# Rows gathered straight into the residual, D added eight tiles later, chunk-parity columns and a scan of six products

**Profile.** How to read it: one execution, slowest core, us unless ns; L and a number is a source line. 1 busy time by engine, 2 the same in 40 slices (tenths; PEclk the granted TensorE clock), 3 DMA queues, 4 the chain that set the end, 5 groups by cost and what they waited for, 6 DMA issues and landing times.

```text
span 633.0 us, 9862 instructions
## 1 busy us (share of the span) xinstructions
PE 592.1 (94%) x3320; PEld 512.3 (81%) x3320; DVE 448.3 (71%) x882; ACT 240.0 (38%) x417; POOL 163.0 (26%) x168
## 2 busy tenths in 40 slices
PE   6779898898988999869999999999999999999996
PEld 4557687787877888758998898899889988988985
DVE  3786787978869853367777767776876777677764
ACT  3133554544435432023344234343433442443342
POOL 6665767677766200010000000000000000000000
PEclk9789999999999999889999999999999999999999
DMA  6132221212212001001002002001020020020002
GB/s 184 41 120 97 89 75 38 66 33 83 83 34 66 0 33 67 1 1 34 16 19 68 33 0 66 33 25 42 33 66 11 22 66 33 0 66 33 21 13 69
DMA packets 18291, 29.77 MB, mean 47 GB/s; under 512 B 2784, under 2 KB 13664, under 8 KB 18272
## 3 DMA queue, kind: packets, MB, share of 16 engines
q1 hardware_dynamic: 15200, 21.14, 10.2%
q0 software_dynamic: 3072, 8.39, 4.4%
HBM read 16.94 MB, written 12.58 MB: 47 GB/s over the span
## 4 chain that ended last, share of the span: by engine, by line
PE 70%; DVE 12%; POOL 7%; issue 6%; ACT 2%; DMA 1%; POOLq 0%; DVEq 0%; ACTq 0%
PE up_ps L578 28%; PE st_ps L593 14%; PE xt_ps L384 8%; DVE xn L854 6%; PE up_ps L363 5%; PE xt_ps L373 4%; PE xt_ps L363 3%; POOL stage L309 3%; PE st_ps L363 3%; POOL rstd L319 3%; DVE bn L843 2%; PE st_ps L521 2%; PE up_ps L393 1%; DVE vT L875 1%; POOL idx_t L306 1%
## 5 line engine op out<-in xcount | busy, mean ns | idle before, releaser
L578 PE MATMUL up_ps<-xT,w_ff 128*128 128x512 f32 x768 | 191.3, 393 | 0.0
L578 PEld LDWEIGHTS up_ps<-xT,w_ff 128*128 128x128 f32 x768 | 138.9, 188 | 25.8
L785 ACT ACTIVATE work<-up_ps 128x512 f32<-128x512 f32 x96 | 57.6, 600 | 175.8 <-PE up_ps L578 175.8
L1061 DVE TENSOR_TENSOR work<-up_ps,work 128x512 f32<-128x512 f32 x96 | 66.2, 689 | 70.4 <-ACT work L785 70.4
L593 PEld LDWEIGHTS st_ps<-w_ff,hT 128*128 128x128 f32 x768 | 97.9, 188 | 4.0
L593 PE MATMUL st_ps<-w_ff,hT 128*128 128x256 f32 x768 | 100.4, 280 | 0.0
L363 PE MATMUL up_ps<-xT,w 128*128 128x512 f32 x384 | 97.3, 403 | 0.6 <-DVE xT L861 0.6
L317 POOL TENSOR_SCALAR var_eps<-mv 128x4 f32<-128x4 f32 x32 | 8.7, 273 | 326.9 <-DVE mv L833 326.1
L363 PEld LDWEIGHTS up_ps<-xT,w 128*128 128x128 f32 x384 | 72.3, 191 | 17.3 <-issue 1.0
L309 POOL DMA_INDIRECT stage<-table,idx_t x64 | 71.1, 1111 | 27.4 <-issue 13.7
L1053 DVE TENSOR_TENSOR hT<-work,hT 128x512 fp32r<-128x512 f32 x96 | 65.7, 684 | 2.1 <-ACT hT L792 0.6
(11 more groups left out here) (106 smaller groups left out, 637.9 us busy)
## 6 DMA issues: line engine op xcount, KB each, us to landing
out<-hres SPq DMA_DIRECT2D x16, 512.0 KB, 2.9
bv_dram<-bv SPq DMA_DIRECT2D x8, 512.0 KB, 3.0
s_in<-bv_dram SPq DMA_DIRECT2D x8, 512.0 KB, 4.3
stage<-table,idx_t POOLq DMA_INDIRECT x64, 2.9
hres<-w_gate SPq DMA_DIRECT2D x1, 768.0 KB, 4.5
hres<-w_up SPq DMA_DIRECT2D x1, 768.0 KB, 6.1
raw<-w_down SPq DMA_DIRECT2D x1, 768.0 KB, 7.8
raw<-a_t SPq DMA_DIRECT2D x1, 256.0 KB, 2.8
```

Of the source, the lines that this page charges most:

```text
L578: mm = pe.matmul(up_ps[:, 2 * (m % 2) + side, :], w_gu[:, ws, k, c:c + P], xT[:, rs, k, :], start=n == 0, stop=n == KD * len(parts) - 1)
L785: act.activation(silu[:, m % 2, :], up_ps[:, 2 * (m % 2), :], ACT.Silu, scale=SCALE).then_inc(silu_set, 1)
L1061: dve.tensor_tensor(hid[:, m % 2, :], up_ps[:, 2 * (m % 2) + 1, :], silu[:, m % 2, :], ALU.mult).then_inc(hid_set, 1)
```

**Starting point.**

| quantity | value |
|---|---|
| time, median of 3 (lowest to highest) | 638.73 us (635.53 to 640.57) |
| profiled execution, span | 633.0 us |
| PE, PEld, DVE busy | 592.1, 512.3, 448.3 us |
| ACT, POOL busy | 240.0, 163.0 us |
| 0 to 50 us: PE, DVE, POOL busy | 34.97, 31.15, 32.29 us |
| 50 to 235 us: PE, DVE, POOL busy | 172.57, 146.62, 109.99 us |
| 235 to 275 us: PE, DVE busy | 35.27, 15.68 us |
| 275 to 633 us: PE, DVE busy | 349.29, 254.89 us |

**Reference program.**

```python
h = take(table, x)                                   # rows of 256 values
n = layernorm(h)
u = gelu(n @ Wu.T + bu) * sigmoid(n @ Wg.T + bg)
uB = u @ Bm.T
s_t = s_(t-1) @ A.T + uB_t                           # along the sequence, s_0 = 0
h = h + s_t @ Cm.T + D
n = layernorm(h)
h = h + (silu(n @ (wg/127).T) * (n @ (wu/127).T)) @ (wd/127).T
```

**Patch.** Rows are gathered straight into `hres`, three tiles ahead, and statistics and normalisation read them there. D is added in place by GpSimd, one group at a time, eight tiles later. The index tensor is laid out for this on the host, so that GpSimd's copy of four indices is gone. Columns of a tile are ordered by chunk parity, then chunk pair, then sequence, so that both halves of a tile are contiguous in the scan. Pairs of chunks replace the groups of four: one product closes the pairs, four with strides 1, 2, 4 and 8 link them, and one spreads the starts. The product A^48 is gone. In the first tile each group has its own semaphore, its normalisation is moved ahead of other work on VectorE, and one of the three mixed weights is formed later. The output is stored as [step, partition, group, value], and the host puts it in order.

```diff
-INNER = 4
+INNER = 2
 OUTER = CHUNKS // INNER
 LAST = OUTER - 1
-STRIDES = (1, 2, 4)
+STRIDES = (1, 2, 4, 8)
+HALF = BATCH * OUTER
 FF_PARTS = 6
+D_LAG = 8
 HI, LO = 0, 1
 SCALE = 1.0 / 127.0
...
-        ends_i = s_end.rearrange("p k (bq i) -> p k i bq", i=INNER)
-        sT_i = sT.rearrange("p s k (bq i) -> p s k i bq", i=INNER)
-        start_i = start.rearrange("p k (bq i) -> p k i bq", i=INNER)
-
-        start_q = start.rearrange("p k (b q i) -> p k i q b", q=OUTER, i=INNER)[:, :, 0]
+        ends_i = s_end.rearrange("p k (i c) -> p k i c", i=INNER)
+        sT_i = sT.rearrange("p s k (i c) -> p s k i c", i=INNER)
+        start_i = start.rearrange("p k (i c) -> p k i c", i=INNER)
         m64 = xn[:, 0:2, :]
-        group_end = xn[:, 2, :].rearrange("p (k bq) -> p k bq", k=KD)
-        group_end_q = xn[:, 2, :].rearrange("p (k b q) -> p k q b", k=KD, q=OUTER)
+        group_end = xn[:, 2:4, :]
         silu = work[:, 0:2, :]
         hid = work[:, 2:4, :]
...
                                pattern=[[-1, P]], channel_multiplier=1).then_inc(ident_set, 1)
             pool.wait_ge(ld_idx, 16)
-            def gather(j, p):
-
-                pool.tensor_copy(idx_t[:, p, :], idx[:, :, j]).then_inc(idx_set, 1)
-                wait_alone(pool, idx_set, j + 1)
-                for g in range(GROUPS):
+            def gather(j, semaphores, first=0, end=GROUPS):
+
+                for g in range(first, end):
                     pool.indirect_dma_start(
-                        out=stage[:, p, g, :], out_offset=None, in_=table,
-                        in_offset=bass.IndirectOffsetOnAxis(ap=idx_t[:, p, g:g + 1], axis=0),
-                    ).then_inc(gathered[p], 16)
+                        out=hres[:, j * GROUPS + g, :], out_offset=None, in_=table,
+                        in_offset=bass.IndirectOffsetOnAxis(ap=idx[:, j, g:g + 1], axis=0),
+                    ).then_inc(semaphores[g], 16)
             def rstd_of(n):
                 pool.wait_ge(eps_set, n + 1)
                 pool.tensor_tensor(rstd[:, :], var_eps[:, :], neg_half[:, :], ALU.pow).then_inc(rstd_set, 1)
-            gather(0, 0)
-            gather(1, 1)
+            gather(0, first_rows)
+            gather(1, [gathered[1]] * GROUPS, 0, 2)
+            rstd_of(0)
+            gather(1, [gathered[1]] * GROUPS, 2, 4)
+            pool.sem_inc(rows_in, 1)
+            gather(2, [gathered[0]] * GROUPS)
+
+            def tile_in(j):
+
+                if j > 0:
+                    rstd_of(j)
+                if j + 1 < STEPS:
+                    pool.wait_ge(gathered[(j + 1) % 2], ((j + 2) // 2) * GROUPS * 16)
+                    pool.sem_inc(rows_in, 1)
+                if j + 3 == STEPS - 3:
+                    pool.wait_ge(fflo_set, 2)
+                if j + 3 < STEPS:
+                    gather(j + 3, [gathered[(j + 1) % 2]] * GROUPS)
+
+            def add_d(j):
+
+                if j % 2 == 0:
+                    pool.wait_ge(y_added, j + 2)
+                else:
+                    pool.wait_ge(xn_set, j + 1)
+                for g in range(GROUPS):
+                    rows = hres[:, j * GROUPS + g, :]
+                    pool.tensor_tensor(rows, rows, d_row[:, :], ALU.add).then_inc(d_added, 1)
+
             pool.wait_ge(ld_small, 48)
-
-            def tile_in(j, p, n_before, more):
-
-                pool.wait_ge(gathered[p], (n_before + 1) * GROUPS * 16)
-                pool.sem_inc(rows_in, 1)
-                rstd_of(j)
-                pool.tensor_tensor(tiles(j), stage[:, p, :, :],
-                                   d_row[:, None, :].to_broadcast([P, GROUPS, DIM]), ALU.add).then_inc(hres_set, 1)
-                if more:
-                    pool.wait_ge(xn_set, j + 1)
-                    pool.wait_ge(hres_set, j + 1)
-                    gather(j + 2, p)
-
-            def tiles_in(i, more=True):
-                tile_in(2 * i, 0, i, more)
-                tile_in(2 * i + 1, 1, i, more)
...
+            for j in range(STEPS):
+                tile_in(j)
+                if j >= D_LAG:
...
             def boundary(bank, matrix, state, cols, count):
-                pe.wait_ge(start_set, count)
+                if count:
+                    pe.wait_ge(start_set, count)
                 for m in range(KD):
                     for k in range(KD):
                         mm = pe.matmul(bank[:, m * cols:(m + 1) * cols], matrix[:, k, m * P:(m + 1) * P],
                                        state(k), start=k == 0, stop=k == KD - 1)
                 mm.then_inc(bst_done, 1)
-            def inner(i):
-                boundary(st_ps[:, 0], m16, lambda k: start_i[:, k, i, :], BATCH * OUTER, i)
-
             def outer(n):
-                stride = STRIDES[n]
-                boundary(st_ps[:, 0], powers_of_a[6 + n][0], lambda k: group_end_q[:, k, 0:LAST - stride, :],
-                         BATCH * (LAST - stride), INNER + n)
-
-            small(up_ps[:, 2, :], powers_of_a[5][1], m16).then_inc(m48_done, 1)
-            inner(1)
+                cols = BATCH * (LAST - STRIDES[n])
+                pe.wait_ge(pow_set, 2 * (n + 4) + 1)
+                boundary(st_ps[:, 0], powers_of_a[5 + n][0], lambda k: group_end[:, k, 0:cols], cols, n + 1)
+
+            pe.wait_ge(send_set, 2)
+            boundary(st_ps[:, 0], m16, lambda k: ends_i[:, k, 0, :], HALF, 0)
             power(6, up_ps[:, 0])
-            inner(2)
+            outer(0)
             power_plain(6, up_ps[:, 1])
-            inner(3)
+            outer(1)
             power(7, up_ps[:, 3])
-            for n in range(len(STRIDES)):
-                outer(n)
+            outer(2)
+            outer(3)
             pe.wait_ge(zero_set, 1)
             pe.wait_ge(early_set, 1)
-
-            pe.wait_ge(m48_set, 1)
-            for bank, matrix in ((xt_ps[:, 0], m16), (xt_ps[:, 1], powers_of_a[5][0]), (st_ps[:, 0], m48)):
-                boundary(bank, matrix, lambda k: start_i[:, k, 0, :], BATCH * OUTER, INNER + len(STRIDES))
+            boundary(xt_ps[:, 0], m16, lambda k: start_i[:, k, 0, :], HALF, len(STRIDES) + 1)
             def true_states(ps, state):
...
             def norm_stats(n):
-                if isinstance(n, int) and n < 2:
-                    dve.wait_ge(gathered[n], GROUPS * 16)
-                else:
+                if not (isinstance(n, int) and n == 0):
                     wait_alone(dve, rows_in, n + 1)
                 for g in range(GROUPS):
-                    last = dve.bn_stats(bn[:, g, :], stage[:, n % 2, g, :])
+                    if isinstance(n, int) and n == 0:
+                        dve.wait_ge(first_rows[g], 16)
+                    last = dve.bn_stats(bn[:, g, :], hres[:, n * GROUPS + g, :])
                 last.then_inc(bn_set, 1)
                 mean_variance(n)
-            def norm_apply(n, src):
+            def norm_apply(n, first_row):
                 dve.wait_ge(rstd_set, n + 1)
                 if not (isinstance(n, int) and n == 0):
                     dve.wait_ge(xt_done, 2 * n)
                 for g in range(GROUPS):
-                    rows = stage[:, n % 2, g, :] if src is stage else hres[:, (n - STEPS) * GROUPS + g, :]
-                    last = dve.tensor_scalar(xn[:, g, :], rows, mv[:, g, 0:1], rstd[:, g:g + 1],
+                    last = dve.tensor_scalar(xn[:, g, :], hres[:, first_row * GROUPS + g, :], mv[:, g, 0:1], rstd[:, g:g + 1],
                                              ALU.subtract, ALU.mult)
                 last.then_inc(xn_set, 1)
...
+            norm_apply(0, 0)
+            power_out(0, 1, st_ps[:, 1])
             w_lo(4, bt, raw[:, 4])
-            power_out(0, 1, st_ps[:, 1])
-            mix_lo(0, abt)
-            norm_apply(0, stage)
-            mix_lo(1, cbt)
-            mix_lo(2, cat)
+            mix_lo(0, abt, up_ps[:, 2])
...
-            dve.memset(start_q[:, :, 0, :], 0.0).then_inc(zero_set, 1)
+            dve.memset(start_i[:, :, 0, 0:BATCH], 0.0).then_inc(zero_set, 1)
             dve.wait_ge(send_set, 2)
-            dve.tensor_copy(start_i[:, :, 1, :], ends_i[:, :, 0, :]).then_inc(start_set, 1)
-            dve.wait_ge(m48_done, 1)
-            dve.tensor_copy(m48, up_ps[:, 2, :].rearrange("p (k n) -> p k n", k=KD)).then_inc(m48_set, 1)
-
-            def boundary(dst, bank, own, count):
+
+            def boundary(dst, bank, own, cols, count):
                 dve.wait_ge(bst_done, count)
-                dve.tensor_tensor(dst, bank[:, 0:KD * BATCH * OUTER].rearrange("p (k c) -> p k c", k=KD), own,
+                dve.tensor_tensor(dst, bank[:, 0:KD * cols].rearrange("p (k c) -> p k c", k=KD), own,
                                   ALU.add).then_inc(start_set, 1)
-            boundary(start_i[:, :, 2, :], st_ps[:, 0], ends_i[:, :, 1, :], 1)
+            boundary(group_end, st_ps[:, 0], ends_i[:, :, 1, :], HALF, 1)
             power_out(6, 0, up_ps[:, 0])
-            boundary(start_i[:, :, 3, :], st_ps[:, 0], ends_i[:, :, 2, :], 2)
```

(103 more changed lines are left out.)

**After the run.** Faster: a run takes 3.6% less time than it did.

The changed kernel took 615.12 us (median of 4, 613.82 to 615.54) where the kernel before took 637.13 us (635.45 to 640.57) on the same chip: a ratio of 0.9639, 95% interval 0.9604 to 0.9674, or 22.0 us less. The profiled executions have spans of 633.0 and 613.0 us, which is 20.0 us. In the new kernel GpSimd's adds of D follow the gathers of its loop from tile eight on, and those of the last eight tiles follow the loop.

A forecast was written before the change was run, and what follows sets the result against it. TensorE was taken to set the pace, stopping in phase one where normalised rows come late. Savings of 9 (steady part), 4 (start) and 4.5 us (scan) sum to 17.5, so 638.7 falls to 621 us, range 612 to 630.

The forecast's parts named there:

- the main term: Phase one, steady stretch: moving GpSimd's D addition away from VectorE's normalisation takes back 9 of TensorE's 10.8 us of waits.
- the late adds cannot meet a normalisation: Phase one: D additions after the gathers, with next tile's rstd behind them, never run beside a normalisation; supports the 9 us.
- Start: First tile: normalisation of tile 0 moved ahead and no longer beside the add, so first transposes come 4 us earlier.
- Scan: Chunk scan, first product to outputs: six products instead of nine take it from 23.4 to about 19 us, 4.5 us less.
- The forecast way to the other side: From tile eight, stretched gathers make GpSimd's rstd 3 to 4 us late eight times, giving 648 us; slower by over 1%: 0.04.

**Why the prediction was right, and where one of its terms was not.**

The forecast was 621 us with a range of 612 to 630, and faster by over 1%; the kernel took 615.12 us against 637.13. It was right on the direction and on the main cause and 4.5 us too cautious in the gain (17.5 us, from 9 in the steady part of phase one, 4 at the start and 4.5 in the scan). One term, the scan's, rested on the wrong reason. And one step of the main term did not hold to the end: that the late adds cannot meet a normalisation.

**The main cause is that GpSimd's addition of D no longer runs beside VectorE's normalisation, in 13 of 16 tiles of phase one.** Both engines read SBUF then, and the one that starts second waits. Before, the add began 0.05 us ahead (147.70 and 147.75 us), lasted 2.37 us, and the normalisation of one tile, four pieces of 256 columns, took 3.45 us instead of 1.4 (the prediction called the four pieces four tiles; the cost for each normalisation is the same); TensorE waited 10.8 us in six waits for it. Two runs show the cost from both sides. Moving the add behind the normalisation in the kernel before, and nothing else, gave 627.45 us beside 636.19. In the changed kernel, putting adds of that size back beside the normalisation gave 628.82 us, where the same kernel with no adds at all took 613.77; the steady part of phase one grew from 169.32 to 179.97 us, of which TensorE's waits for the normalised rows are 6.3 us. The rest of that run's 15 us is in part another thing: its first add also delays tile one's gathers, and its first states came 6.5 us later. The GPSIMD Engine Reference of the Trainium skill (Key points) says that GpSimd shares its SBUF interfaces with VectorE and that they contend where VectorE is in a 2-port mode or has two SBUF inputs. The trace agrees: normalisations and `vT` subtractions (these with two SBUF inputs) are stretched beside an add, by 2.0 and 1.35 us, and an operation with one input in PSUM is not (1.27 us for two beside the adds of the last tiles).

**Steady part, predicted 9 us, measured 11.3.** The prediction counted only TensorE's waits for the normalised rows, 10.8 us, and took 2 us off for adds that meet other work. Of the 11.3 us, 8.2 came with the add merely moved behind the normalisation in the kernel before. There it still met the `vT` subtraction (2.63 us for two instead of 1.28, `vT` being the low part of the values that TensorE multiplies next), and TensorE waited 3.1 us for that. After the whole change, with the adds behind the gathers, only 0.6 us of this wait is left, and the steady part is 3.1 us shorter. How those 3.1 us divide between the adds' place and the earlier gathers was not tried. The late adds do meet VectorE's multiplications, as foreseen (2.19 us for two instead of 1.28), but on VectorE's slack: leaving them out gave 613.77 against 615.12 us, which the intervals don't tell apart.

The prediction said that the late adds cannot meet a normalisation, because they come after the gathers and ahead of the next rstd. This step failed in the last three tiles of phase one. There are no gathers left there, so the adds follow rstd at once, and the normalisations took 2.98, 2.65 and 3.06 us, where they take 1.38 with the adds left out. That it cost little (waits of TensorE of 0.4 us for normalised rows and 0.6 us for `vT`) was not foreseen.

**Start, predicted 4 us, measured 3.1.** The first transposes begin 4.3 us earlier, at 16.22 instead of 20.55 us, as forecast; with the add merely moved behind the normalisation in the kernel before they began at 17.59. The wide products that follow begin 5.4 us earlier, at 19.96 instead of 25.38 us. Some 2.3 us of these 5.4 are given back by the time the first chunk states are copied, at 62.48 us. The prediction put no price on what the new order does to tile one: its rstd now stands behind ten gathers in GpSimd's program, so that VectorE is idle 4.64 us ahead of tile one's normalisation and TensorE 2.37 us ahead of its transposes, and the lead is down from 6.1 us (23.20 instead of 29.28 us, at the second set of wide products) to 3.6 us (30.34 instead of 33.89) there. The granted clock was 0.50 of 2.4 GHz from 32 to 36 us, shortly after this idle time, where it was 1.00 in the kernel before. But the kernel before had its own low stretches, and over the first 50 us the clock was 0.93 after the change and 0.90 before. The size of this term is not sharp: two kernels with the same start took 62.48 and 61.63 us for it.

**Scan, predicted 4.5 us for "three products fewer", measured 6.7 from the copy of the last states, and the reason is another.** This is the term of the sum that failed. From its first product to the outputs, the stretch that the prediction took from 23.4 to about 19 us, the scan took 23.38 us before (249.29 to 272.67) and 17.14 after (234.46 to 251.60): 6.2 us less. The kernel before with all nine products, but with their columns put in contiguous order, took 629.72 us beside 635.3, and its scan, from the copy on, 18.80 us; before it was 24.95 us, after the change, with six products, 18.28. So the layout gives 6.15 of the 6.67 us. The 0.5 us that are left are less than the 1.5 us (an estimate) which two of the nine products lost to a granted clock of 0.50, so a gain from fewer products isn't shown. The kernel before with the six-product scan and nothing else took 630.0 us beside 636.19, no less than the one with nine. The trace of the kernel before has both figures, 2.06 us for a product of 128 columns read at a stride of four values and 1.89 us for one of 256 columns in a row, both at the full clock, and the prediction named contiguous columns only in passing. Six products of 112 to 256 columns in place of nine of 48 to 128 carry more columns in all (1232 against 992). The rule on SBUF cachelines in Advanced Engine Details and Errata of the Trainium skill (Memory Cachelines) bears on it: lines are of 16 bytes, and an access pattern that takes one value from each is slower. Four float32 values are 16 bytes, and the trace agrees: 2.06 against 1.10 us, at the same full clock.

**The forecast way to the other side did not come.** It was that GpSimd, with gathers and adds for every tile from eight on, brings rstd late. From 50 to 230 us GpSimd waited 58.8 us in eleven waits for VectorE's statistics (21.8 us in seven before), so it was early in most tiles. In two there was no room left: the adds ended at 135.55 and 159.66 us, and the statistics had been ready since 135.37 and 159.49, so rstd came some 0.2 us late there, not 3 to 4.

**What to carry to other kernels.**

When two engines that share a way into SBUF start together off the same event, look at the second one's duration in the timeline beside its duration elsewhere; if it is longer by nearly the first one's length, put the less urgent operation where the other engine works from PSUM or has slack, which here took one moved wait for 8.7 of the 22 us. Look at the last turns of the loop as well: where the work that stood between two operations runs out, they meet again. In a serial chain of small products, look at the order of columns before the number of products: a stride of 16 bytes nearly doubled a product of 128 columns here (2.06 against 1.10 us). And price both ends of a change by a run each (the part alone in the old kernel, the part taken back in the new one), and look at the granted clock of both stretches before you compare them, as the term that is named first need not be the one that pays.

**What the runs showed of the hardware that was not expected.**

- The collision follows who starts first and holds for the whole instruction: beside an add of 2.4 us the longest single piece of a normalisation took 2508 ns, where the median of all is 403 ns. Beside a GpSimd add of 1024 columns (2.40 us) two subtractions took 2.63 us where 1.28 us is usual. With the add cut in four pieces, VectorE and GpSimd took turns: four pieces took 3.79 us together, two multiplications 2.19 us. Operations with one input in PSUM were not stretched at all beside such pieces (1.27 us for two).
- A gather's issue by GpSimd hardly costs the normalisation anything: beside one it took 1.48 us, against 1.38 us with none.
- Float32 columns at a stride of 16 bytes, read and in part written, slowed three engines: TensorE's product of 128 columns took 2.06 instead of 1.10 us, VectorE's addition of 256 columns 0.61 instead of 0.42 us, ScalarE's copy of 256 columns 0.66 instead of 0.42 us. The strided product took about 2.0 us at a granted clock of 0.50 as at 1.00, the contiguous one 2.05 and 1.05 to 1.16.
- The output's transfers took 2.6 us from issue to landing after the change and 2.9 before, with the rows of a tile in one piece per partition (the number of packets in all fell from 18291 to 11764), and phase two did not get faster: 344.8 us before and 345.5 after. That the layout made the transfers shorter is likely but not shown, as the transfers of the chunk states, whose layout stayed, went from 3.0 to 2.6 us as well.
